# Head transposes behind the next scores, one joint last head norm, and batch 0's projection and second norm one pair later

## The diff under test

- The head transposes "O" and the other late uses of T0 move from the end of a unit to the next unit, behind its first `scores_b` and `scores_a`.
- Batch 0's attention transposes, projection, residual sum and second norm each come one unit later, its normalised tokens' transposes in unit 14.
- The token sum of the router was ScalarE's accumulation in the copy of `h2T`. It becomes a matmul with a vector of ones (`token_sums`), copied by VectorE; the logits (`logits`) have banks of their own and no longer use T0.
- The last two quads are normalised together ("O", 3), where there were two parts ("Oq", 6) and ("Oq", 7). A clearing matmul ahead of the last values goes.
- The second expert's up weights of batch 0 are copied by ScalarE, where VectorE did it; the shares come ahead of the last head norm on VectorE; and the order of batch 0's expert matmuls changes.

```diff
-EARLY = {11: ("attnT", 0), 14: ("router", 0)}
-LATE = {6: ("O", 0), 10: ("O", 1), 11: ("proj", 0), 13: ("h2T", 0), 14: ("O", 2)}
+EARLY = {14: ("h2T", 0)}
+ROUTE = 14
+LATE = {6: ("O", 0), 10: ("O", 1), 11: ("attnT", 0), 12: ("proj", 0), 14: ("O", 2)}
...
-T0_ORDER += [("Oq", 6), ("Oq", 7), ("attnT", 1), ("proj", 1), ("h2T", 1), ("router", 1)]
+T0_ORDER += [("O", 3), ("attnT", 1), ("proj", 1), ("h2T", 1)]
... GpSimd, for i in range(UNITS)
-                if i == 12:
+                if i == 13:
                     pool.wait_ge(t0_read, reads_up_to(T0_ORDER, ("proj", 0)))
                     pool.wait_ge(folded, 3)
                     pool.tensor_tensor(x2[:, 0:QT, :], tproj[:, :].rearrange("p (t d) -> p t d", d=D), xg[:, 0:QT, :],
                                        ALU.add).then_inc(x2_ready, 1)
-                if i == 13:
+                if i == 14:
                     norm_power(B)
                 if i + LEAD < UNITS:
                     max_columns(i + LEAD)
... ScalarE, for i in range(UNITS)
                 exps(i, 0)
-                if EARLY.get(i) == ("attnT", 0):
+                if LATE.get(i - 1) == ("proj", 0):
+                    act.wait_ge(t0_filled, uses_up_to(T0_ORDER, ("proj", 0)))
+                    nc.scalar.activation(tproj[:, :], T0[:, 0:S], ACT.Copy, scale=tg[:, 0:1]).then_inc(t0_read, 1)
+                if LATE.get(i - 1) == ("attnT", 0):
                     attnT_copy(0)
+                if EARLY.get(i) == ("h2T", 0):
+                    h2T_copy(0)
                 exps(i, 1)
... ScalarE, behind the units
             experts = load_experts(0)
+            pick_up_last(0, experts)
+            pick_down(0, 0, experts)
             gelu(0, 0)
             gelu(0, 1)
-            pick_down(0, 0, experts)
... VectorE, for i in range(UNITS)
                 if i + LEAD < UNITS:
                     row_max(i + LEAD, 0)
-                if EARLY.get(i) == ("router", 0):
-                    route_logits(0)
                 if i + 1 < ACT_FROM:
                     qB_copy(i + 1)
-                if i == 12:
+                if i == 13:
                     second_stats(0)
-                if EARLY.get(i) == ("router", 0):
+                    mean_and_variance(B)
+                    variance_eps(B)
+                if i == ROUTE:
+                    second_norm(0)
+                    copy_sum(0)
+                    route_logits(0)
                     route_index(0)
                     pick_up(0, 0)
-                if i == 13:
-                    second_norm(0)
                 if i + LEAD < UNITS:
                     row_max(i + LEAD, 1)
-                if i == 12:
-                    mean_and_variance(B)
-                    variance_eps(B)
... VectorE, behind the units
             route_top(0)
-            pick_up(0, 1)
+            load_expert(0, 1)
             last_o_copy()
-            o_sums(("Oq", 6))
-            o_norm(("Oq", 6))
-            o_sums(("Oq", 7))
-            o_norm(("Oq", 7))
+            route_shares(0)
+            o_sums(("O", 3))
+            o_norm(("O", 3))
             last_attnT_copy()
-            route_shares(0)
             residual(1)
... TensorE, new functions
+                if name == ("O", 3):
+                    for m in range(2):
+                        if m == 0:
+                            pe.wait_ge(oT_ready, 4)
+                        else:
+                            up(0, 0)
+                            pe.wait_ge(oT_last, 1)
+                        for t in range(QT):
+                            last = nc.tensor.transpose(T0[:, (2 * t + m) * P:(2 * t + m + 1) * P],
+                                                       oT[:, m, t * P:(t + 1) * P], ident[:, :])
+                    last.then_inc(t0_filled, 1)
...
+            def token_sums(b):
+
+                pe.wait_ge(consts_ready, 3)
+                if b == 0:
+                    pe.wait_ge(a_read, PAIRS * (UNITS - 1) + 1)
                 else:
+                    pe.wait_ge(oT_last, 1)
+                for t in range(QT):
+                    pe.wait_ge(h2_ready, QT * b + t + 1)
+                    last = nc.tensor.matmul(routeBank[b][:, 0:1], h2[:, b * QT + t, :], ones[:, :],
+                                            start=(t == 0), stop=(t == QT - 1))
+                last.then_inc(sum_filled, 1)
... TensorE, for i in range(UNITS)
                 scores_b(i, 0)
                 if i + LEAD < UNITS:
                     scores_a(i + LEAD, 0)
+                if i - 1 in LATE:
+                    small(LATE[i - 1])
                 if i == 0:
                     pe.wait_ge(qf_ready, 1)
                 scores_b(i, 1)
+                if EARLY.get(i) == ("h2T", 0):
+                    token_sums(0)
                 if i in EARLY:
                     small(EARLY[i])
...
                 scores_b(i, 3)
+                if i == ROUTE:
+                    logits(0)
                 if q >= 0:
                     values(q, r + 1)
-                if i in LATE:
-                    small(LATE[i])
... TensorE, behind the units
-            nc.tensor.matmul(lastV[:, :], zeros[:, 0:P], zeros[:, :], start=True, stop=True)
             for kt in range(KT):
                 values(QUADS - 1, kt)
-            small(("Oq", 6))
-            up(0, 0)
-            small(("Oq", 7))
+            small(("O", 3))
             up(0, 1)
             small(("attnT", 1))
             up(0, 2)
             small(("proj", 1))
             up(0, 3)
-            for n in range(3):
-                down(0, n)
-                up(0, n + 4)
+            down(0, 0)
+            up(0, 4)
+            down(0, 1)
+            up(0, 5)
+            down(0, 2)
+            token_sums(1)
+            small(("h2T", 1))
+            logits(1)
+            up(0, 6)
+            down(0, 3)
+            up(0, 7)
             add_base(0)
-            small(("h2T", 1))
-            down(0, 3)
-            small(("router", 1))
-            up(0, 7)
             down(0, 4)
```

More of the change, by code:

```diff
@@ L57 @@
     T0_ORDER += [LATE[_i]] if _i in LATE else []
-T0_ORDER += [("Oq", 6), ("Oq", 7), ("attnT", 1), ("proj", 1), ("h2T", 1), ("router", 1)]
-O_ORDER = [("O", 0), ("O", 1), ("O", 2), ("Oq", 6), ("Oq", 7)]
+T0_ORDER += [("O", 3), ("attnT", 1), ("proj", 1), ("h2T", 1)]
 READERS = {("stack", 1): 2}
@@ L144, in build @@
         hsum = sb("hsum", [P, B])
+        ones = sb("ones", [P, 1])
+        zin = sb("zin", [P, B, 2, E])
+        zcut = sb("zcut", [P, B, 2, E])
         rt = sb("rt", [P, B, 8, E])
         top = sb("top", [P, B, E])
-        largest = sb("largest", [P, B, 2, E])
         idx = sb("idx", [P, B, E], u32)
@@ L183, in build @@
         k_transposed, q_transposed = sem("k_transposed"), sem("q_transposed")
-        w1e_last = sem("w1e_last")
+        w1e_last = [sem(f"w1e_last{n}") for n in range(B)]
         x2_ready = sem("x2_ready")
@@ L199, in build @@
         z_ready, ez_ready = sem("z_ready"), sem("ez_ready")
+        sum_filled, sum_read = sem("sum_filled"), sem("sum_read")
+        logits_filled, logits_read = sem("logits_filled"), sem("logits_read")
         idx_ready, chosen = sem("idx_ready"), sem("chosen")
@@ L212, in build @@
         lastV = bankA[3]
+        routeBank = [bankA[0], bankA[3]]
         kst_blocks = kst[:, :, :, :].rearrange("p u t (j c) -> p (u t j) c", c=HB)
@@ L329, in _ @@
             pool.memset(vx[:, :, :, DK:DK + 1], 1.0).then_inc(pads_ready, 1)
+            pool.memset(ones[:, :], 1.0).then_inc(consts_ready, 1)
             def cut_half(group, keys):
@@ L372, in router_powers @@
                 pool.wait_ge(z_ready, 2 * b + 1)
-                power(euler[:, :], rt[:, b, 1, :], rt[:, b, 2, :], ez_ready)
+                power(euler[:, :], zcut[:, b, 0, :], rt[:, b, 2, :], ez_ready)
                 pool.wait_ge(z_ready, 2 * b + 2)
@@ L416, in _ @@
             norm_power(B + 1)
+            router_powers(1)
             output_base(1)
-            router_powers(1)
             for b in range(B):
@@ L480, in o_copy @@
                 what, n = name
-                before = O_ORDER.index(name) - 1
-                if what == "O":
+                if n > 0:
+                    act.wait_ge(t0_filled, uses_up_to(T0_ORDER, ("O", n - 1)))
+                if n < 3:
                     act.wait_ge(pv_done, 2 * n + 2)
-                    if before >= 0:
-                        act.wait_ge(t0_filled, uses_up_to(T0_ORDER, O_ORDER[before]))
                     act_copy(oT[:, :, :], bankV[:, :].rearrange("p (n s) -> p n s", n=2)).then_inc(oT_ready, 1)
                 else:
-                    act.wait_ge(pv_done, n + 1)
-                    act.wait_ge(t0_filled, uses_up_to(T0_ORDER, ("O", 2)))
-                    act_copy(oT[:, n % 2, :], bankV[:, 0:S]).then_inc(oT_ready, 1)
+                    act.wait_ge(pv_done, QUADS - 1)
+                    act_copy(oT[:, 0, :], bankV[:, 0:S]).then_inc(oT_ready, 1)
             def attnT_copy(b):
@@ L498, in h2T_copy @@
```

(85 more changed lines are left out.)

## The program it belongs to

```
x   = x + tanh(g0) * xattn(layernorm(x), ctx)          # softmax(q k^T / sqrt(8)) v, then Wo, bo
h   = layernorm(x)
rw  = softmax(mean_tokens(h) @ Wr + br)                # one choice of experts for each batch
w,i = top_k(rw, 2);  w = softmax(w)
y   = h + sum_k w_k * (gelu(h @ W1[i_k] + b1[i_k]) @ W2[i_k] + b2[i_k])
x   = x + tanh(g1) * (layernorm(y) * gamma + beta)
```

## Baseline

| | |
|---|---|
| time, median of 3 | 91.25 us |
| profiled execution, its time | 90.3 us |
| its span | 88.3 us |
| PE busy | 77.0 us (87%) |
| DVE busy | 66.4 us (75%) |
| ACT busy | 57.7 us (65%) |
| POOL busy | 44.2 us (50%) |
| granted clock of PE | 1.0 of full speed |
| chain that ended last | PE 54%, DVE 23%, ACT 8%, issue 6% |

### Profiler output for the unedited kernel

One profiled execution on the slowest core, in us unless ns is written; L12 is line 12 of the kernel. 1 busy time (PEld: TensorE's weight loads), 2 busy tenths in 40 slices (PEclk: granted clock), 3 DMA queues, 4 the chain that ended last, 5 costly groups with the idle time before them and its releaser, 6 DMA issues.

```text
span 88.3 us, 2083 instructions
## 1 busy us (share of the span) xinstructions
PE 77.0 (87%) x694; PEld 41.8 (47%) x696; DVE 66.4 (75%) x160; ACT 57.7 (65%) x120; POOL 44.2 (50%) x116
## 2 busy tenths in 40 slices
PE   4949599779799999999999999879898899999920
PEld 1238575233234342543425344234254698989910
DVE  3288579999999999898997779974634791558681
ACT  0053467466977779588997889897974664299200
POOL 6670888854576775666744631448200060722240
PEclk9999999999999999999999999999999999999999
DMA  1987999665626249062199970000000000000101
GB/s 28 290 271 146 317 395 195 123 133 112 122 59 119 59 58 121 14 119 59 33 132 252 369 288 9 0 0 0 0 0 7 0 0 0 0 4 0 33 30 59
DMA packets 14090, 8.74 MB, mean 99 GB/s; under 512 B 11648, under 2 KB 12672, under 8 KB 14080
## 3 DMA queue, kind: packets, MB, share of 16 engines
q1 hardware_dynamic: 13504, 8.02, 39.5%
q10 hardware_dynamic: 576, 0.60, 2.3%
HBM read 5.60 MB, written 0.26 MB: 66 GB/s over the span
## 4 chain that ended last, share of the span: by engine, by line
PE 54%; DVE 23%; ACT 8%; issue 6%; DMA 3%; POOL 2%; POOLq 1%; ACTq 0%; DVEq 0%
PE bankV L1014 12%; DVE nmax L674 12%; PE bankB L1002 9%; PE T L926 7%; PE pairA L977 5%; PE pairA L1063 5%; ACT pr L473 4%; DMA xs<-x_in 3%; PE pairA L1014 2%; PE bankB L1078 2%; PE pairA L1078 2%; PE bankV L1078 2%; ACT oT L428 2%; PE bankB L918 2%; PE bankB L1063 2%
## 5 line engine op out<-in xcount | busy, mean ns | idle before, releaser
L674 DVE TENSOR_REDUCE nmax<-pairA 128x2 f32<-128x1024 f32 x32 | 38.3, 1222 | 4.0 <-PE pairA L977 3.5
L473 ACT ACTIVATE pr<-bankB 128x512 f32<-128x512 f32 x64 | 35.0, 597 | 6.9 <-PE bankB L1002 6.3
L1002 PE MATMUL bankB<-qB,kT 64*128 64x256 bf16 x128 | 21.0, 272 | 1.3 <-ACT pr L473 1.1
L1014 PE MATMUL bankV<-pr,vx 128*9 128x256 f32 x224 | 17.3, 381 | 0.4 <-ACT oT L428 0.4
L977 PE MATMUL pairA<-kT,qT 64*128 64x512 bf16 x64 | 16.6, 379 | 0.6 <-DMA kT<-kst 0.5
L1002 PEld LDWEIGHTS bankB<-qB,kT 64*128 64x128 bf16 x128 | 7.2, 94 | 11.3 <-issue 4.0
L322 POOL TENSOR_TENSOR rstd<-veps,half 128x2 f32<-128x2 f32 (+1 forms) x8 | 5.0, 627 | 13.5 <-DVE veps L612 8.4
L346 POOL CAST qst<-nmax 128x4 bf16<-128x4 f32 x14 | 2.8, 201 | 15.0 <-DVE nmax L674 15.0
L530 ACT ACTIVATE pr<-pairA,b1e 128x256 f32<-128x256 f32 x12 | 5.3, 465 | 2.4 <-PE pairA L1063 2.4
L1063 PE MATMUL pairA<-h2T,w1e 128*128 128x256 f32 x24 | 6.6, 384 | 0.0
L1014 PEld LDWEIGHTS bankV<-pr,vx 128*9 128x9 f32 x224 | 3.4, 88 | 6.1 <-issue 5.9
(11 more groups left out here) (155 smaller groups left out, 133.0 us busy)
## 6 DMA issues: line engine op xcount, KB each, us to landing
w1s<-w_in SPq DMA_DIRECT2D x4, 512.0 KB, 6.9
w2s<-w_in SPq DMA_DIRECT2D x4, 512.0 KB, 6.1
cT<-ctx_in SPq DMA_DIRECT2D x2, 256.0 KB, 4.2
w<-w_in ACTq DMA_DIRECT2D x2, 128.0 KB, 3.0
xs<-x_in SPq DMA_DIRECT2D x1, 256.0 KB, 3.0
out_dram<-yo SPq DMA_DIRECT2D x4, 64.0 KB, 1.6
row<-rows_in ACTq DMA_DIRECT2D x1, 197.0 KB, 3.8
row<-rows_in ACTq DMA_DIRECT2D x1, 128.0 KB, 4.3
```

What stands on the lines that cost most here:

```text
L473: nc.scalar.activation(pr[:, q % 2, (i % 2) * 2 + j, 2 * half_:2 * half_ + 2, :], bankB[k % 2][:, :].rearrange("p (t s) -> p t s", t=2), A ...
L674: nc.vector.reduce_max(nmax[:, i, t, :], pairA[c % PAIRS][:, :, :], axis=AX.X, negate=True).then_inc(a_read, 1)
L1002: last = nc.tensor.matmul(bankB[c % 2][:, t * S:(t + 1) * S], kT[rows, i, kt * P:(kt + 1) * P], qB[rows, i % RING, :], start=True, stop=True)
L1014: last = nc.tensor.matmul(bank[32 * n:32 * n + DK + 1, first:first + S], vx[:, b * KT + kt, 4 * quad + n, :], pr[:, q % 2, n, kt, :], star ...
```

## Expected

VectorE's row maxima and ScalarE's exponentials were taken to set the pace, TensorE waiting for both. Terms: +2.2 - 0.4 (ScalarE idle time absorbed) - 0.2 (tail) - 0.3 (head transposes) = +1.3 us, giving 92.5 us, range 91.0 to 93.6.

## Measured

Run time went up by 7.5%.

The changed kernel takes 97.93 us (median of 4 runs, 97.47 to 98.17) against 91.19 us (90.52 to 91.41): slower, ratio 1.0747, 95% interval 1.0674 to 1.082. The forecast was 92.5 us, at most 93.6. The profiled execution took 98.16 us, its span is 96.2 us.

A forecast was written before the change was run, and what follows sets the result against it.

The forecast's parts named there:

- where the kernel would wait, and why: Pairs 13 and 14: GpSimd's power comes behind the last maximum's columns, so TensorE and ScalarE's second exponential meet the tokens late.
- the last row maximum: VectorE, pair 13: expected to end near 58.2 us, hardly before the earlier 58.52, so the 1.2 us gain is spent.
- the delay of that exponential: ScalarE's second exponential of pair 14: expected to start near 61.2 us, not 59.0 as before, 2.2 us later.
- the way from it to the normalised tokens: Behind the last maximum: 0.5 us of columns, 0.73 of power, 0.6 of normalising and gaps, tokens at about 60.2 us.
- their sums, transposes and ScalarE's copy: Pair 14: 0.6 us for TensorE's sums and transposes, then 0.4 us for ScalarE's copy, ahead of its second exponential.
- what a wait costs: TensorE's wait for the normalised tokens in pair 14: counted through the 2.2 us delay, with no term for the clock.
- a gain ahead of pair 13: Pair 11: removing ScalarE's 0.59 us wait and TensorE's wait for attention transposes brings pair 13 about 1.2 us earlier.
- A further gain of 0.3 us: Earlier head transposes of pair 6: expected to take 0.3 us off the kernel's time.
- the norm itself: Batch 0's second norm, behind GpSimd's power: normalising was expected to take 0.6 us.
- the tail: Shares ready before ScalarE scales the first down weights (1.11 us wait before), but TensorE awaits batch 1's norm: 0.2 us gained.

## Afterwards

### Why the prediction was wrong, point by point

**The main cause.** On TensorE the sums and transposes of batch 0's normalised tokens now stand in pair 14 (a pair is a unit of two heads, 0 to 15), ahead of that pair's values and last stack of maxima, while the norm was moved so late on the other engines that its result was not there. TensorE waited 2.63 us with nothing to do, and its granted clock fell from 1.0 to 0.5, which is from 2.4 to 1.2 GHz, and stayed there for about 10 us. With the wait left in but filled with 12 matmuls of zeros, the kernel took 94.18 us and not 97.93: the half clock costs 3.75 us by the medians, 3.3 by the two traces. With GpSimd's power for this norm put ahead of the last maximum's columns instead, the kernel took 92.68 us, and the clock held: 5.3 of the 6.7 us lost hang on that wait and what it did to the clock.

**Right: where the kernel would wait, and why.** The forecast said that GpSimd raises the norm's power only behind the columns of the last row maximum, that TensorE meets the missing tokens in pair 14, and that this holds up ScalarE's second exponential of the pair. The order of the chain in the trace is this one. Putting the power first took 1.5 us more off than the fill alone did (94.18 - 92.68).

**Too small: the delay of that exponential.** Forecast were 2.2 us; it started at 64.52 us, or 63.54 without the 0.98 us that this execution was late from its start, against 59.0 before: 4.5 us. The last row maximum ended 1.4 us later than forecast, the way from it to the normalised tokens took 2.26 us and not 2.0, and their sums, transposes and ScalarE's copy took 1.7 us and not 1.0, against 1.06 with the wait filled and the clock held.

**Wrong: what a wait costs.** The sum took TensorE's waiting as lost time only, at an unchanged clock. This is the main step that failed: it put the loss of clock at nothing, without a reason, and by itself it is 3.3 to 3.75 us. It is not the only one, as with the clock held the kernel still took 94.18 us, above the 93.6 at the top of the forecast's range. Eight matmuls of one set of values took 1.04 us behind the wait and 0.62 us before the change, the two row times of one instruction group at half and at full clock, and the clock was still low when pair 15 ran, though TensorE was busy again. The page "TensorE: Matmul & The Clock Gate" of the Trainium skill, section "What's actually happening", says that the engine's clock is gated by how busy the engine has been recently; the trace agrees, with 1.00 before the wait, 0.70 in the second microsecond of it and 0.50 behind it, and so does the run with the wait filled, at 1.00 throughout that stretch.

**Wrong: a gain ahead of pair 13.** The forecast had pair 13 come 1.2 us earlier, as the head transposes no longer stood ahead of ScalarE's next scores and TensorE no longer waited in pair 11. Instead pairs 6 to 13 lost 0.9 us: 0.55 up to pair 9, then 0.26 gained in pair 11, then 0.6 lost in pairs 12 and 13. The 0.59 us that ScalarE waited in pair 11 moved to the next exponential of the pair, as a wait of 0.53 us. A further gain of 0.3 us was counted for the head transposes of pair 6. With those of pairs 6 and 14 alone moved, the kernel took 91.8 us against 91.07, and the 0.55 us up to pair 9 were all there: VectorE, busy for 75% of the span before where ScalarE was for 65%, waits 0.51 us for them, since the head norm still stands ahead of its next row maximum. The forecast looked at the engine that a move frees and not at the reader of what is moved. So the last row maximum ended at 60.54 us and not at 58.2; without the 0.98 us of the start, at 59.56. Just ahead of it VectorE stood idle for 0.73 us until GpSimd's residual sum was there, a wait that the forecast did not count. What lost the 0.5 us in pair 13 was not tested alone.

**Too small: the norm itself.** I took 0.6 us for the normalising from before, where it ran alone. Now it took 1.00 us, as it falls together with GpSimd's sum for the output base, 0.72 us long, which begins 0.07 us ahead of it. With the power first the two don't meet and it took 0.59 us. The kernel before shows the same for batch 1, where the two fell together; in the run with the power first that norm stands apart and took 0.58 us:

```profile
71.81 0.75 POOL L389 TENSOR_TENSOR xo<-x,bet 128x256 f32<-128x256 f32 x1
71.90 1.00 DVE L617 TENSOR_SCALAR h<-x,mv,rstd 128x128 f32<-128x128 f32 x2
```

The page "GPSIMD Engine Reference" of the Trainium skill, section "1. Specifications", says that GpSimd shares its interfaces to SBUF with VectorE and that the two contend for some forms of instructions. The rows agree with such a contention (1.00 us together, 0.58 and 0.59 apart), but no run here moved that sum alone or shows whether this norm is one of the forms.

**Too small: the tail.** 0.2 us were forecast, 0.5 us came. The shares now precede the last head norm, and ScalarE's 1.11 us wait before scaling the first down weights is gone.

**The sum as measured.** By the medians: 3.75 us for the clock, 1.5 us for the part of the wait that GpSimd's order makes, and 1.6 us for the rest (92.68 - 91.07), which holds 0.7 us for the head transposes of two pairs and what is left of the wait in pair 14 (0.88 us on TensorE), less the tail's gain. The three parts add to 6.85 us and not to 6.74, as the kernel before took 91.07 us beside these runs and 91.19 beside the changed kernel. By the traces, from ScalarE's copy of `oT` at the end of pair 5 to its last one, so that neither the start nor the tail is in it: 29.98 us before, 32.34 with the power first, 34.10 with the wait filled, 37.41 in the changed kernel. This gives 3.3 us for the clock, 1.8 for GpSimd's order and 2.4 for the rest, of which 0.9 lie ahead of pair 14, 1.0 in pair 14 and 0.5 behind it; the tail then gives back 0.5. Beyond the head transposes, no run took this rest apart.

### What to carry to other kernels

When a piece of work is moved on one engine, look for its place in the order of every engine that makes or reads it: here one GpSimd instruction behind the wrong neighbour cost 5.3 us with the clock that it brought down, and one VectorE norm left in its old place made the moved transposes cost 0.55 us up to pair 9. A wait on TensorE is dearer than its length once the clock falls in it, so a schedule that leaves it idle for some microseconds needs the work moved, or other matmuls put in; a loss much over the sum of the waits is a reason to read the granted clock first. And two traces are best compared from a point behind their start, as the start alone differed by 0.98 us here.

### What I had not expected of the hardware

- An idle time of 2.63 us, amid a stretch in which TensorE had been busy for 3.97 of 4 us, cost half of the clock for about 10 us, and the clock was down before work began again. An idle time of 0.88 us in the same place left it at 1.00.
- Twelve matmuls of zeros in that idle time were enough to hold the clock at 1.00.
- VectorE's normalising of two tiles took 0.59 us alone and 1.00 us beside a GpSimd sum of 0.7 us that reads the same `x`.
- With the same code, the first microseconds differ between executions: four float32 matmuls that start between 6 and 8 us took 0.61 us in three of the six traces and 1.06 us in the others, and the work behind them came 0.9 to 1.5 us later, while the clock column reads 1.00 there.
